# Identity matmuls into an unread bank while TensorE waits, at five places of a two-layer kernel

**Profile.** How to read it: one execution, slowest core, us unless ns; L and a number is a source line. 1 busy time by engine, 2 the same in 40 slices (tenths; PEclk the granted TensorE clock), 3 DMA queues, 4 the chain that set the end, 5 groups by cost and what they waited for, 6 DMA issues and landing times. The chain is left out here.

```text
span 2396.0 us, 39260 instructions
## 1 busy us (share of the span) xinstructions
PE 1851.9 (77%) x12452; PEld 1084.8 (45%) x12452; DVE 1696.0 (71%) x2332; ACT 1288.3 (54%) x2501; POOL 1085.2 (45%) x1397
## 2 busy tenths in 40 slices
PE   3788888865317999237999899998989988666995
PEld 2466666664204666222333333333333333544774
DVE  3477777786616999659888888888888884442443
ACT  3688888883202333214666666666666666311442
POOL 2488888884274777133332333233322220355442
PEclk9788989986558999668999999999999999678997
DMA  5233333334111111255555455545554441211224
GB/s 205 80 98 96 94 94 94 94 97 170 37 52 33 43 43 42 85 179 161 157 157 157 130 157 157 157 131 157 157 158 137 139 127 33 73 34 51 59 59 133
DMA packets 253057, 258.36 MB, mean 108 GB/s; under 512 B 21913, under 2 KB 201946, under 8 KB 252602
## 3 DMA queue, kind: packets, MB, share of 16 engines
q1 hardware_dynamic: 244218, 238.03, 33.2%
q0 software_dynamic: 8640, 17.84, 2.2%
HBM read 151.76 MB, written 104.04 MB: 107 GB/s over the span
## 5 line engine op out<-in xcount | busy, mean ns | idle before, releaser
L2157 ACT ACTIVATE at_prob<-at_T 128x512 f32<-128x512 f32 x1024 | 555.5, 595 | 317.1 <-PE at_T L2071 224.6
L2219 DVE TENSOR_REDUCE at_part<-at_S 128x2 f32<-128x1024 f32 x512 | 616.3, 1221 | 11.1
L381 POOL TENSOR_TENSOR all_XN<-mb_h,mb_Crep 128x1024 f32<-128x1024 f32 x128 | 301.3, 2366 | 70.7 <-DVE mb_h L578 65.8
L2143 PE MATMUL at_AC<-at_prob,a_Vg 128*32 128x512 f32 x2048 | 272.7, 604 | 0.3 <-ACT at_prob L2157 0.2
L2071 PE MATMUL at_T<-all_ident,a_slab 128*128 128x128 f32 x1408 | 224.6, 286 | 0.0
L2217 DVE TENSOR_TENSOR at_S<-at_S,a_slab 128x400 f32<-128x400 f32 (+4 forms) x320 | 153.1, 478 | 81.7 <-PE at_S L2045 62.5
L2071 PEld LDWEIGHTS at_T<-all_ident,a_slab 128*128 128x128 f32 x1408 | 148.8, 141 | 79.9 <-issue 79.9
L1959 POOL TENSOR_TENSOR a_slab<-a_slab,at_qe 128x32 f32<-128x32 f32 x128 | 31.3, 245 | 328.4 <-DMA a_slab<-skew 324.5
L474 ACT ACTIVATE mb_ub<-mb_uT,mb_BT 128x256 f32<-128x256 f32 x352 | 149.2, 496 | 38.6 <-DVE mb_uT L542 38.6
L2045 PE MATMUL at_S<-a_KL,a_Q 64*128 64x512 bf16 (+3 forms) x768 | 130.8, 337 | 48.0 <-DVE at_Qm L2192 24.2
L703 PE MATMUL mb_Y<-all_ident,all_XN 128*128 128x128 f32 x1024 | 146.5, 296 | 25.5 <-POOL all_XN L381 25.5
(11 more groups left out here) (282 smaller groups left out, 3901.4 us busy)
## 6 DMA issues: line engine op xcount, KB each, us to landing
skew<-at_qe SPq DMA_DIRECT2D x128, 400.0 KB, 3.1
a_slab<-skew SPq DMA_DIRECT2D x128, 400.0 KB, 3.9
mb_Crep<-mamba_bc SPq DMA_DIRECT2D x128, 256.0 KB, 3.3
mb_Brep<-mamba_bc SPq DMA_DIRECT2D x40, 256.0 KB
ffn_rows<-all_zero SPq DMA_DIRECT2D x18, 520.0 KB, 5.6
e_xs<-ffn_rows SPq DMA_DIRECT2D x142, 65.0 KB, 1.8
a_Q<-qk_parts SPq DMA_DIRECT2D x64, 96.0 KB
a_KL<-qk_parts SPq DMA_DIRECT2D x64, 96.0 KB
```

What stands on the lines that cost most here:

```text
L381: pool.tensor_tensor(hc[:, t % NK, :, :], h[:, t % NH, :, :], Crep[:, t % NC:t % NC + 1, :].broadcast_to([P, C, W]), ALU.mult).then_inc(s[ ...
L2143: last = pe.matmul(AC[STRIP * h:STRIP * (h + 1), :], Vg[:, x // 2 % 2, kt, h, :], prob[:, (32 * x + 4 * p + h) % NPROB, :], start=(p == 0) ...
L2157: nc.scalar.activation(prob[:, g % NPROB, :], T[:, m % 3, :], ACT.Exp).then_inc(s["t_done"], 1)
L2219: dve.tensor_reduce(part[:, q % 2, half, h:h + 2], S[:, n % 2, :, :], AX, ALU.max, negate=True).then_inc(s["s_done"], 1)
```

**Starting point.**

- median of three runs: 2402.04 us (2400.44 to 2402.22)
- the profiled execution: 2397.72 us, span 2396.0 us
- TensorE matmul busy: 1851.9 us, 77% of the span
- VectorE / ScalarE / GpSimd busy: 1696.0 / 1288.3 / 1085.2 us
- mean granted TensorE clock: 0.894

**Task.**

```python
x = x + _L0_attn_ref(_layernorm(x), ...)
x = x + _L0_ffn_ref(_layernorm(x), ...)     # layernorm, router (8 experts, top 2), expert layernorm + two up matmuls + down
x = x + _L1_attn_ref(_layernorm(x), ...)    # 16 heads of 8, band of relative positions
x = x + _L1_ffn_ref(_layernorm(x), ...)     # router (7 experts, top 2), SwiGLU experts and a shared one
...
logits = xf @ router_w
scores, idx = jax.lax.top_k(logits, K)
```

**Change tried.** A helper issues float32 matmuls of the 128x128 identity with itself into a PSUM bank that nobody reads. It is called at the head of TensorE's program in three normalizations (56 matmuls each), behind the two counting matmuls of the second routing (40), and in front of the first expert tiles (100). The last waits for a mark that GpSimd sets ahead of its last eight scatters.

```diff
+def keep_busy(pe, bank, ident, count):
+
+    for _ in range(count):
+        pe.matmul(bank, ident[:, :], ident[:, :], start=True, stop=True, skip_group_check=True)
...
@@ layernorm
                 @block.tensor
                 def _(pe):
+                    if busy:
+                        keep_busy(pe, unread[:, :], ident, busy)
                     for g in range(T // 4):
...
@@ FoldAndDispatch.scatter
                 if k:
                     pool.wait_ge(cargo.copied, c + 1)
+                if k and c == cargo.T // tiles - 1:
+                    pool.memset(self.mark[:, :], 0.0).then_inc(self.near_end, 1)
                 for t in range(c * tiles, (c + 1) * tiles):
...
@@ FoldAndDispatch.spread_bias
+        pe.wait_ge(self.bias_ok, 2 * experts.E)
+        pe.wait_ge(self.near_end, 1)
+        keep_busy(pe, self.A[:, 0, 0:P], self.ident, 100)
...
@@ ffn0
-            layernorm(nc, "ln1", X, XN, XT, ident, var_scale=1.0 + EPS, var_bias=EPS * EPS,
+            layernorm(nc, "ln1", X, XN, XT, ident, busy=56, var_scale=1.0 + EPS, var_bias=EPS * EPS,
...
@@ ffn1
-            layernorm(nc, "ln4", X, XN, XT, ident, loads=start_loads, router=router, carry=fill_cargo)
+            layernorm(nc, "ln4", X, XN, XT, ident, busy=56, loads=start_loads, router=router, carry=fill_cargo)
             router.finish(nc)
-        route(nc, "rt1", score, False, slot, gate, tile_expert, 0, 0)
+        route(nc, "rt1", score, False, slot, gate, tile_expert, 0, 0, ident, busy=40)
...
@@ attn1
-        layernorm(nc, "ln3", X, XN, XT, ident, update=update,
+        layernorm(nc, "ln3", X, XN, XT, ident, busy=56, update=update,
```

More of the change, by code:

```diff
@@ L79, in _ @@
                 pool.wait_ge(built, 4)
+def keep_busy(pe, bank, ident, count):
+    for _ in range(count):
+        pe.matmul(bank, ident[:, :], ident[:, :], start=True, stop=True, skip_group_check=True)
 def layernorm(nc, name, src, out, outT, ident, var_scale=1.0, var_bias=EPS, gb=None, gb_in=None, loads=None,
-              update=None, after=None, router=None, carry=None):
+              update=None, after=None, router=None, carry=None, busy=0):
     T, D = src.shape[1], src.shape[2]
@@ L98, in layernorm @@
         tp = room.ps("tp", [P, 4, 4, P])
+        if busy:
+            unread = room.ps("unread", [P, P])
         names = ("epsed", "summed", "averaged", "centred", "squared", "spread", "rooted", "inverted", "scaled",
@@ L743, in wait, with route @@
         eng.wait_ge(self.cleared, 16 * self.fills)
-def route(nc, name, score, softmax_gates, slot, gate, tile_expert, lead_tiles, lead_expert):
+def route(nc, name, score, softmax_gates, slot, gate, tile_expert, lead_tiles, lead_expert, ident, busy=0):
     T, E = score.shape[1], score.shape[2]
@@ L987, with __init__ @@
 class FoldAndDispatch:
-    def __init__(self, room, experts, cargo, slot, gate, buffer):
-        self.experts, self.cargo, self.slot, self.gate, self.buffer = experts, cargo, slot, gate, buffer
+    def __init__(self, room, experts, cargo, slot, gate, buffer, ident):
+        self.experts, self.cargo, self.slot, self.gate, self.buffer, self.ident = experts, cargo, slot, gate, buffer, ident
         self.ebW = room.sb("ebW", [P, experts.E, P])
+        self.mark, self.near_end = room.sb("mark", [P, 1]), room.sem("near_end")
         self.A, self.B = room.ps("A", [P, 2, 512]), room.ps("B", [P, 2, 512])
@@ L1291, in ffn0 @@
             router = Router(inner, router_w, None, score)
-            layernorm(nc, "ln1", X, XN, XT, ident, var_scale=1.0 + EPS, var_bias=EPS * EPS,
+            layernorm(nc, "ln1", X, XN, XT, ident, busy=56, var_scale=1.0 + EPS, var_bias=EPS * EPS,
                       gb=(gb[:, 0, :], gb[:, 1, :]), gb_in=(loaded, 32), loads=start_loads, router=router)
             router.finish(nc)
-        route(nc, "rt0", score, True, slot, gate, tile_expert, 0, 0)
+        route(nc, "rt0", score, True, slot, gate, tile_expert, 0, 0, ident)
         with Room(nc, "fd") as inner:
             layernorm(nc, "ln2", XN, cargo.rows[:, 0, :, 0:D], None, ident,
-                      after=FoldAndDispatch(inner, experts, cargo, slot, gate, buffer))
+                      after=FoldAndDispatch(inner, experts, cargo, slot, gate, buffer, ident))
         experts_ln(nc, buffer, cargo, tile_expert, ident, experts)
```

**After the run.** About level: a run takes 0.37% more time than it did.

| | before | changed |
|---|---|---|
| median | 2402.04 us (2399.31 to 2404.07, 9 runs) | 2409.67 us (2406.81 to 2414.61, 9 runs) |
| ratio | | 1.0037, 95% interval 1.0026 to 1.0048, that is 6 to 12 us slower (the medians alone differ by 7.6 us, 0.32%) |
| profiled span | 2396.0 us | 2407.9 us |
| TensorE matmul busy | 1851.9 us | 1929.7 us |
| mean granted clock | 0.894 | 0.908 |

A forecast was written before the change was run, and what follows sets the result against it. Where the change acts, the path was taken to run through other engines with TensorE waiting. Expert tiles +5.5, second routing +3 and last normalization -3 gave about +6 us: 2408 us, range 2397 to 2416.

The forecast's parts named there:

- The slip of 8.5 us in front of the expert tiles: Before the first expert tiles: 200 filling passes end near 738.5, so the next stage starts at 739.5, not 731.0.
- The 3 us lost in the second routing: Second routing: 80 filling passes end near 2119.2, VectorE had ended the stage at 2116.0; everything behind starts 3 us later.
- the warmer matmuls behind it would lie off the path: Behind the second routing's filling: warmer first matmuls run beside the scatters, so they shorten nothing.
- The 3 us said to come back in the first expert tiles: First expert tiles: full clock cuts the first tiles' 1.91 us to 1.02, about 3 us back, net +5.5 with the slip.
- The gain in the last normalization: Last normalization: after filling, full clock lasts a few microseconds of transposes and 7-column router products, gain 3 us.
- the mix does not hold the clock: Last normalization: sparse transposes and 7-column products never raised the clock, so were expected not to hold it either.
- No gain in the first and third normalization: First and update normalizations: filling ends 7 us or more before most real work, so the clock falls again: nothing.
- the forecast's 6 us: Whole kernel: net slowdown of about +6 us, summed from +5.5, +3 and -3.

**Why the prediction was right, and which terms were not.**

The forecast was 2408 us with a range of 2397 to 2416, slower as the likeliest outcome; 2409.67 us was measured. The medians differ by 7.6 us, and the ratio of the runs is 1.0037 (1.0026 to 1.0048), 6 to 12 us slower.

**The main cause is that two fillings end after everything else of their stage, and every stage ends with a barrier.** In front of the first expert tiles the 100 identity matmuls run for 23.90 us, until 738.45, and the next stage's load goes out at 739.62. From the last scatter to that load it takes 16.19 us in place of 8.94, so 7.25 us are lost. With that filling alone taken out the kernel took 2400.65 us, 1.0004 of the kernel before (0.9991 to 1.0017), and the distance was 8.90 us. With it shortened to 62 matmuls, and the routing's to 22, it took 2397.68 us, 0.9994 (0.9982 to 1.0006), though 252 of 308 matmuls were still issued. So it is where a filling ends that costs, and not that it runs.

**The slip of 8.5 us in front of the expert tiles was the right mechanism, a little too large.** The sum priced 200 passes at 0.117 us and added 2 us for the slow start, 25.3 us. The filling took 23.90 us: at full clock a pass took about 0.11 us (164 of them between 720 and 738), and the slow start cost the 2 us. The whole stage slipped by 7.25 us.

**The 3 us lost in the second routing were right:** 2.84 us by the trace. Its filling ends 3.1 us after VectorE. Without it the stage had its old length (10.51 us against 10.49 from the counting matmul to the first scatter). The medians with it and without it (2400.65 and 2398.69 us, both without the filling in front of the first expert tiles) do not separate it from nothing. That the warmer matmuls behind it would lie off the path fits too: from the first scatter to the end of the kernel it is 278.7 us, against 278.1 before.

**The 3 us said to come back in the first expert tiles did not come: this is the step that failed.** It took for granted that the clock would outlast the stage's end. TensorE idles 3.04 us there, from 738.45 to 741.49, and the granted clock falls to 0.50 at 741.2; the first tile's product takes 1.91 us, as before the change. The price itself was nearly right: with 62 matmuls ahead of the barrier and 9 more behind it, up to the first transpose, the same product took 1.02 us, and the first two tiles 5.51 us in place of 7.84, so 2.3 us.

**The gain in the last normalization was mis-sized, 0.7 us where 3 were forecast.** The forecast was that full clock would last a few microseconds of the transposes and 7-column products. It lasted 0.8 us of them: TensorE was idle for 1.46 us just before, waiting for ScalarE's copies. With 7 more matmuls ahead of that wait, which left 1.52 us idle where the same filling without them left 3.08, the loop lost the clock 2.7 us in and took 15.93 us in place of 18.30. Of its reason, that the mix does not hold the clock, only a part is shown: it did not hold it there, but the idle time lay close in front.

**No gain in the first and third normalization** was right: behind the first transposes TensorE waits 6.02 us for ScalarE in the one, and 10.47 us for VectorE behind the filling in the other. With 28 matmuls more over that first wait, the first router's loop of products took 13.83 in place of 18.31 us, and the first 6.1 us of it ran at full clock.

By the traces the terms now are +7.25 + 2.84 - 0.7 = +9.4 us, inside the 6 to 12 us of the ratio. They lie above the forecast's 6 us because gains of 3 and 2.3 us that it counted did not come, against an overrun that it set 1.3 us too high. So the median lies within 2 us of the forecast partly by luck. The rest of the profiled spans' difference of 11.9 us lies in stages that the change leaves alone (1.3 us before the first touched one) and was not followed up.

**What to carry to other kernels.**

Filling an idle engine is free only while it ends before the stage's last other work: set its count from the trace (here 0.11 us a pass, and 1 to 3 us more where it started at half clock), against the row that ends last there and not against the row that is to be made quicker. Here it paid only where it reached nearly up to the work meant to profit: the same idea, shortened at the barrier and carried over the gaps, turned a loss of 0.37% into a gain of 0.32% (2391.89 us, ratio 0.9968). Then ask whether that work can keep the clock by itself. Here the two router loops of transposes and narrow products lost it after 6.5 and 2.7 us, and gained 4.5 and 2.4 us of their 18.

**What the runs showed of the hardware.**

- TensorE's clock can fall while the engine shows no idle time: in the kernel with identity matmuls over the gaps behind the fillings as well it was busy for all of 2070 to 2072 and the clock went from 1.00 to 0.50 (2.4 to 1.2 GHz) at about 2072. What ran there were four transposes and eight products of 7 columns in turn, since 2069.31; the 1.52 us before that were idle. In the same kernel's first router normalization such a mix (8 columns), with no idle time ahead of it, ran at 1.00 for 6.1 us, until the engine waited. Begun at half clock, the mix stayed at 0.50 for all of its 18 us in the kernel before.
- Transposes without a break did raise it. In the changed kernel's attention output TensorE transposes from 2053.2 to 2059.4, and the window 2058 to 2060 shows 0.80, 2060 to 2062 shows 1.00; the first matmul starts at 2059.44, and 0.80 puts the rise near 2058.8.

```profile
2056.00:2058.00 2.00, 2.00 (x11) 2.00 (x11) 1.45 (x1) 1.45 (x3) 0.00 (x0) 0.50 0.00 0
2058.00:2060.00 2.00, 2.00 (x17) 2.00 (x15) 0.00 (x0) 1.73 (x4) 0.00 (x0) 0.80 0.00 0
```

  The Trainium skill, "TensorE: Matmul & The Clock Gate", section "Part 4: PE-mode transpose", says that the full clock does not engage for transposes, since they do not count as busy in the same way. This trace differs for a dense run of them in float32, and the measurement decides. The mix with narrow products, which never reached the full clock by itself, agrees with the page.
- The identity matmuls did not slow what ran beside them: GpSimd's scatters came every 1.26 us, as without them, and VectorE's work on the first chunk of the first router normalization took 12.73 us against 12.72.
